# Normalising probabilities on GpSimd, and copying one of two turned probability tiles on VectorE, in a two-layer attention kernel

### What does this kernel compute?

```python
x = x + cluster_layer(_gn(x))            # layer 0: 1x1 convolutions, cosines, argmax, weighted sums
qkv = einsum('bcyx,oc->boyx', _gn(x), qkv_w) + qkv_b     # layer 1
attn = stack([einsum('bhdyx,bhdyx->bhyx', q * scale, kp[shifted by i]) for i in range(49)], axis=2)
attn = softmax(attn + bias_table, axis=2)
out = sum(attn[:, :, i] * vp[shifted by i] for i in range(49))
x = x + einsum('bcyx,oc->boyx', out, proj_w) + proj_b
```

### What was edited?

Two kinds of work move from one engine to another. The multiplication of the four probability tiles by the inverted row sums goes from VectorE to GpSimd in 109 of the 148 supersteps; it stays on VectorE where a next image exists and `g % 37` is 11 to 23. The copy of the second turned duo goes from ScalarE to VectorE in 85 of 148 supersteps; it stays on ScalarE where a next image exists and `g % 37` is 11 to 31. The first duo's copy stays on ScalarE. On VectorE the new copy comes after the first of its side jobs of the superstep, and three argmax stages now follow it, ahead of the other side jobs, where they had come after all side jobs. The inverted row sums are double-buffered. GpSimd's program is put into the order of supersteps, with a multiplication between its older pieces of work.

```diff
+def divider(g):
+    return "dve" if g < SS * (B - 1) and CHUNKS <= g % SS < MINIMA[1] else "pool"
+
+def copier(g):
+    return "act" if g < SS * (B - 1) and CHUNKS <= g % SS < MEAN1 else "dve"
...
-        rden = sb("rden", [128, 4])
+        rden = sb("rden", [128, 2, 4])
...
+        def probabilities(k):
+            p = 2 * k % PROBS
+            return prob[:, p:p + 2, :, 0:NK].rearrange("p a b n -> p (a b) n")
...
-            for img in range(B):
-                inverse_std(img, 0)
...
+            for g in range(-SS, END):
+                lay = cluster(g)
+                if lay and lay[1] == MEAN1:
+                    inverse_std(lay[0], 1)
+                if duos(g - 1) and divider(g) == "pool":
+                    k = g - 1
+                    pool.wait_ge(s_rden.sem, k + 1)
+                    four = probabilities(k)
+                    nc.gpsimd.tensor_tensor(four, four, rden[:, k % 2, :, None].broadcast_to([128, 4, NK]), ALU.mult)\
+                        .then_inc(s_norm.sem, 1)
+                if lay and lay[1] == MEAN0:
+                    inverse_std(lay[0], 0)
+                if lay and lay[1] == CENTRE:
+                    centres_and_chunks(lay[0])
+                if lay and lay[1] == CHUNKS:
+                    rest_of_chunks(lay[0])
...
-                for img, d in turned[1:2]:
-                    copy_turned(img, d)
+                if copier(g) == "act":
+                    for img, d in turned[1:2]:
+                        copy_turned(img, d)
...
+            def copy_turned(img, d):
+                m = 256 * len(DUOS[d])
+                dve.wait_ge(s_tr.sem, s_tr.at(img, d + 1))
+                nc.vector.tensor_copy(probT[:, d % 2, 0:m], psT[0:KA, 0:m]).then_inc(s_trs.sem, 1)
...
-                    if k:
-                        dve.wait_ge(s_norm.sem, k)
-                    nc.vector.reciprocal(rden[:, :], den[:, k % 2, :]).then_inc(s_rden.sem, 1)
-                    dve.wait_ge(s_rden.sem, k + 1)
-                    p = 2 * k % PROBS
-                    four = prob[:, p:p + 2, :, 0:NK].rearrange("p a b n -> p (a b) n")
-                    nc.vector.tensor_tensor(four, four, rden[:, :, None].broadcast_to([128, 4, NK]), ALU.mult).then_inc(s_norm.sem, 1)
+                    if k >= 2:
+                        dve.wait_ge(s_norm.sem, k - 1)
+                    nc.vector.reciprocal(rden[:, k % 2, :], den[:, k % 2, :]).then_inc(s_rden.sem, 1)
+                    if divider(g) == "dve":
                         dve.wait_ge(s_norm.sem, k)
+                        dve.wait_ge(s_rden.sem, k + 1)
+                        four = probabilities(k)
+                        nc.vector.tensor_tensor(four, four, rden[:, k % 2, :, None].broadcast_to([128, 4, NK]), ALU.mult)\
+                            .then_inc(s_norm.sem, 1)
...
-                for job in JOBS[g]:
-                    if emptier(job) == "dve" and job not in urgent:
-                        empty(job)
+                own = [job for job in JOBS[g] if emptier(job) == "dve" and job not in urgent]
+                for job in own[0:1]:
+                    empty(job)
+                if copier(g) == "dve":
+                    for img, d in duos(g - TURN)[1:2]:
+                        copy_turned(img, d)
+                if lay:
+                    amid_jobs(*lay)
+                for job in own[1:]:
+                    empty(job)
```

More of the change, by code:

```diff
@@ L543, in inverse_norms, with centres_and_chunks @@
                     nc.gpsimd.tensor_tensor(q, q, nhalf[0:TOK, 0:1].broadcast_to([TOK, 16]), ALU.pow).then_inc(s_root.sem, 1)
-            for img in range(B):
-                inverse_std(img, 0)
+            def centres_and_chunks(img):
                 if img == 1:
@@ L555, in _, with rest_of_chunks @@
                     chunk(img, 1)
+            def rest_of_chunks(img):
                 for c in range(2, TT):
@@ L561, in _ @@
                 inverse_norms(img, TT - 1)
-                inverse_std(img, 1)
+            for g in range(-SS, END):
[14 more added lines that the diff above has]
+                    rest_of_chunks(lay[0])
         @block.scalar
@@ L939, in before_jobs, with amid_jobs @@
                     normal_band(img, 1)
+            def amid_jobs(img, k):
+                for part in range(2):
+                    if k == MINIMA[part]:
+                        argmax(img, part, "minima")
+                    if k == FIRSTS_OF[part]:
+                        argmax(img, part, "firsts")
+                    if k == MASKS[part]:
+                        argmax(img, part, "masks")
             def after_jobs(img, k):
@@ L956, in after_jobs @@
                         argmax(img, part, "cosines")
[L957 to L962, removed]
                 if k == MEAN1 - 1:
```

### Where does the old version spend its time?

How to read it: one execution, slowest core, us unless ns; L and a number is a source line. 1 busy time by engine, 2 the same in 40 slices (tenths; PEclk the granted TensorE clock), 3 DMA queues, 4 the chain that set the end, 5 groups by cost and what they waited for, 6 DMA issues and landing times.

```text
span 1011.9 us, 28548 instructions; the slowest of 8 cores (1008.1 to 1011.9 us)
## 1 busy us (share of the span) xinstructions
PE 914.3 (90%) x10800; PEld 612.8 (61%) x10800; DVE 680.1 (67%) x2238; ACT 634.9 (63%) x2055; POOL 235.7 (23%) x169
## 2 busy tenths in 40 slices
PE   2787889999989999999999999999999999999887
PEld 1566646676665655676666655676666656666554
DVE  5574577755778687665787677756778666666662
ACT  3130368656567769666576769765577766777773
POOL 4393000267510000266610000265620000000000
PEclk8697899999999999999999999999999999999997
DMA  7112031211212222211213132201113131212310
GB/s 175 32 36 75 9 67 39 53 46 36 53 53 61 59 68 66 53 37 46 52 35 73 43 89 66 54 15 39 46 29 57 29 76 47 60 53 54 65 28 28
DMA packets 58863, 53.16 MB, mean 53 GB/s; under 512 B 10196, under 2 KB 55960, under 8 KB 58728
## 3 DMA queue, kind: packets, MB, share of 16 engines
q1 hardware_dynamic: 57380, 50.64, 21.0%
q10 hardware_dynamic: 1348, 0.71, 0.4%
HBM read 31.11 MB, written 20.28 MB: 51 GB/s over the span
## 4 chain that ended last, share of the span: by engine, by line
PE 69%; ACT 13%; DVE 8%; issue 6%; POOL 3%; DMA 1%; ACTq 0%; DVEq 0%; POOLq 0%
PE bank L1210 13%; PE bank L1037 9%; PE bank L1199 9%; PE bank L1051 8%; PE bank L1094 8%; PE bank L1176 7%; PE bank L1045 6%; ACT prob L591 4%; ACT probT L600 4%; PE bank L1152 3%; POOL nrm L543 3%; ACT sq L626 3%; DVE prob L996 1%; DVE msc L758 1%; PE bank L1121 1%
## 5 line engine op out<-in xcount | busy, mean ns | idle before, releaser
L600 ACT ACTIVATE probT<-bank 112x512 f32<-112x512 f32 (+1 forms) x296 | 173.6, 587 | 177.6 <-PE bank L1210 177.6
L591 ACT ACTIVATE prob<-msc,nmx 128x196 f32<-128x196 f32 x588 | 264.4, 452 | 24.3 <-DVE nmx L758 15.4
L758 DVE CUSTOM_DVE_ANT_0 msc<-bank,bmask 128x196 f32<-128x196 f32 x588 | 177.0, 356 | 92.9 <-PE bank L1199 91.2
L1210 PE MATMUL bank<-id_s,prob 128*112 128x128 f32 x1176 | 186.4, 281 | 26.3 <-ACT probT L600 23.6
L543 POOL TENSOR_TENSOR nrm<-nrm,nhalf 112x16 f32<-112x16 f32 x56 | 164.8, 2960 | 51.2 <-DVE nrm L935 51.2
L1210 PEld LDWEIGHTS bank<-id_s,prob 128*112 128x112 f32 x1176 | 125.3, 134 | 83.8 <-issue 62.2
L996 DVE TENSOR_TENSOR prob<-prob,rden 128x784 f32<-128x784 f32 x148 | 144.3, 975 | 5.1
L1037 PE MATMUL bank<-xband,qk_s 96*128 96x448 f32 x336 | 140.5, 542 | 0.0
L1199 PE MATMUL bank<-kpad,qwin 32*64 32x196 f32 x2352 | 132.8, 336 | 0.8 <-DVE kpad L824 0.8
L1094 PE MATMUL bank<-wq,xtok 97*112 97x288 f32 x448 | 125.5, 419 | 6.3 <-DVE xT L878 3.7
L1176 PE MATMUL bank<-probT,vring 112*32 112x64 f32 (+1 forms) x4704 | 108.5, 225 | 20.0 <-ACT probT L600 19.6
(11 more groups left out here) (132 smaller groups left out, 991.5 us busy)
## 6 DMA issues: line engine op xcount, KB each, us to landing
vring<-value_map SPq DMA_DIRECT2D x256, 73.5 KB
value_map<-vst SPq DMA_DIRECT2D x56, 168.0 KB
out<-xbuf SPq DMA_DIRECT2D x56, 168.0 KB, 2.1
xbuf<-in_x SPq DMA_DIRECT2D x12, 672.0 KB, 6.1
xbuf<-in_x SPq DMA_DIRECT2D x4, 336.0 KB, 7.7
mask_scratch<-in_table SPq DMA_DIRECT2D x48, 1.5 KB
wq<-in_w1t ACTq DMA_DIRECT2D x2, 192.0 KB
mask_scratch<-bmask SPq DMA_DIRECT2D x1, 294.0 KB
```

The source lines that it names most:

```text
L591: last = nc.scalar.activation(prob[:, n % PROBS, j, 0:NK], msc[:, n % SCORED, j, :], ACT.Exp, bias=nmx[:, n % SCORED, j:j + 1], scale=-1.0 ...
L600: nc.scalar.activation(probT[:, d % 2, 0:m], psT[0:KA, 0:m], ACT.Copy).then_inc(s_trs.sem, 1)
L758: last = nc.vector.tensor_tensor_reduce(out=msc[:, n % SCORED, j, :], in0=psS[j][:, NK * (n % 2):NK * (n % 2) + NK], in1=bmask[:, pair, :] ...
L1210: last = mm_t(psT[0:KA, 256 * j + 128 * k:256 * j + 128 * k + 128], prob[:, (STEPS * img + d) % PROBS, j, KA * k:KA * k + KA], id_s[:, :])
```

### What were the times without the change?

| | before |
|---|---|
| median of 3 runs | 1012.72 us (1012.67 to 1013.16) |
| profiled execution, its own time | 1013.74 us |
| its span, slowest core | 1011.9 us (cores 1008.1 to 1011.9) |
| TensorE matmul, busy | 914.3 us (90%) |
| VectorE, busy | 680.1 us (67%) |
| ScalarE, busy | 634.9 us (63%) |
| GpSimd, busy | 235.7 us (23%) |
| chain that ended last, by engine | PE 69%, ACT 13%, DVE 8%, issue 6%, POOL 3%, DMA 1% |

### Faster or slower?

The kernel needs nearly the same time, 0.23% less.

| | before | after |
|---|---|---|
| median | 1012.84 us (11 runs) | 1010.27 us (11 runs) |
| ratio after / before | | 0.9977, 95% interval 0.9968 to 0.9987 |
| span of the slowest core | 1011.9 us | 1008.4 us |
| PE / DVE / ACT / POOL busy | 914.3 / 680.1 / 634.9 / 235.7 us | 914.8 / 641.0 / 595.4 / 397.0 us |

A forecast was written before the change was run, and what follows sets the result against it. TensorE, busy 90% of the span in attention supersteps, was taken to set the time, losing most to waits for probT from ScalarE. Gains of 9 and 1 us less 2 us made 8 us off: 1004.7 us, range 997 to 1014 us.

The forecast's parts named there:

- the prediction's price for what the moves delay: Attention supersteps: 2 us set against the gain for later maxima and for turns that wait for GpSimd.
- a gain of 10 us: TensorE's waits for ScalarE's probT copies: 9 us back before attends and 1 us before turns.
- VectorE has more room after the trade, so the copy arrives earlier: VectorE gets 85 copies (51 us), loses 109 multiplications (106 us); the second copy leaves ScalarE's queue behind three exponents.
- 8.3 us of the attend's waits lie in the last image, three quarters of them come back: Last image, where all second copies move: 8.3 us of attend waits, three quarters counted as gain.
- About 4 us come from the other images: Attend waits outside the last image: 11.3 us, about four in ten supersteps change, say 4 us, three quarters counted.
- The second turn's wait for the first copy stays, but for 1 us: Waits before turns, 23.6 us: mostly for the first copy, which stays; 1 us gained as ScalarE is freer.
- GpSimd's multiplication takes an estimated 2.0 us and fits the 2.7 us of room: Tightest superstep: 784 elements on GpSimd, scaled from 584 ns for 224, should end before the next turn.
- The rival named in the prediction: GpSimd and VectorE slow each other: multiplication 3.5 us, some 30 short supersteps each 0.8 us late, 1027 us; slower 0.15.

### Why the gain was overestimated: what the moves cost beside layer 0, and a change of order that it left out

The prediction was a kernel 8 us faster (1004.7 us, from 1012.72 us); it became 2.6 us faster (1010.27 us, from 1012.84 us).

**The main cause.** The step that failed is the prediction's price for what the moves delay: it set 2 us against a gain of 10 us, and 7.7 us were lost in three places alone, right after the second mean of each of the next images' layer 0. The proof is the run that took both moves back in that one superstep of each image: 1003.44 us, 6.8 us below the changed kernel, with the stretch after it at its old 6.3 us and the granted clock at 1.00. In the changed kernel the three stretches were 1.05, 3.94 and 2.72 us longer. The whole account, by supersteps: the moves gain 6.6 us in the last image, and 1.9 us more there go with a higher clock at the end; a small shift of the order of VectorE's argmax stages gains 4.9 us; against these stand 7.7 us after the second mean, 2.7 us at the centres and some 0.7 us elsewhere, most of it ahead of the first scores.

**Luck.** The sum held nothing for the new order of the argmax stages. Without its 4.9 us the same account comes to some 2.6 us slower than before (an estimate from the supersteps; no run has both moves at all their places and the old order). That the kernel became faster at all is that change's doing.

**What happens there.** VectorE has to form the product of mean and inverse deviation, then normalise a band, then TensorE can project it. In the changed kernel GpSimd started a multiplication of 1.49 us 0.07 us before that product; the product took 1.44 instead of 0.15 us and ended with it. It took 1.45 us with the multiplication alone moved, and 0.15 us with the multiplication back on VectorE in that superstep. At the same time TensorE waited 1.10 us for that multiplication, which had begun 0.61 us late behind GpSimd's inverse deviation and is 0.5 us longer than on VectorE. Which of the two weighs more stays open: where the clock did not fall, TensorE waited for both in turn, 1.10 us for the probabilities and then 0.43 us for the band (before: 0.15 and 0.48 us). With the multiplication alone given back the kernel was no faster (1012.3 us): VectorE's copy then stood behind it, and TensorE waited 1.32 us for the copy. The Trainium skill, page "SBUF — State Buffer", section "SBUF: two separate sides", says that VectorE and GpSimd arbitrate for one pair of ports as an exclusive lock, held for a whole instruction, and that a VectorE operation with two SBUF inputs needs it. Here the trace agrees: a small operation waited for the end of a large one (569.94 and 569.92 us). By the same rule of the Trainium skill VectorE's maxima, with one input in PSUM, should not suffer, and they did not: 356 ns before and after. The trace does not agree everywhere: GpSimd's inverse deviation of 0.69 us has its inputs in SBUF too, and VectorE's two-input multiplication that began 0.08 us behind it in the kernel before took its usual 0.97 us. Where rule and trace differ the measurement decides; what sets the two cases apart no run shows.

**The clock.** The longer wait was not paid once. TensorE stood still for 1.10 us there, against 0.15 us before, and then had 6.8 us of half clock in one image and 3.4 us in another (mean granted clock 0.67 in the first of these stretches). In the image where the clock did not fall the stretch cost 1.05 us; where it fell, 3.94 and 2.72 us. All eight cores behaved alike in this. Without the gap (the kernel before, the argmax order alone, both moves given back there) no core's clock fell at any of the three places; with the multiplication alone given back it fell on some cores and not on others. Counted over the changed kernel and the two runs that moved or gave back the multiplication alone, it fell in 47 of the 72 such stretches (three images, eight cores). What decides that, these runs do not show.

**Step by step.**

- *VectorE has more room after the trade, so the copy arrives earlier.* True on the sum (680.1 to 641.0 us busy) and wrong as an argument. The sum says nothing of the moment. With the copy alone moved, the kernel took 1030.6 us: TensorE waited up to 3.8 us for copies that stood behind reductions and evictions for the next image, and images 1 to 3 lost 8.1, 8.6 and 6.8 us. The multiplication's move cures most of this, and no more: with both moves at all their places but the second mean, the kernel was as fast (1003.4 us) as with both in the last image only (1002.8 us).
- *8.3 us of the attend's waits lie in the last image, three quarters of them come back.* That makes 6.2 us; 6.6 us came, nearly all from the copy: with the copy alone moved the last image gained 7.5 us, its end included. The size was right. The waits account for only part of it: from the image's first scores to those of its last superstep 6.5 us were gained, and the recorded waits of attends fell from 8.5 to 4.0 us, those of turns stayed at 5.5 us; the other 2 us lie in TensorE's busy time, whose ends are modelled.
- *About 4 us come from the other images.* This term failed: nothing came from there through the copy. Over the kernel the attend's wait went from 19.6 us (ScalarE) to 13.5 us (VectorE) plus 5.1 us (ScalarE), and from 130 to 820 us it grew, from 10.3 to 13.5 us.
- *The second turn's wait for the first copy stays, but for 1 us.* Right: 23.6 us before, 21.5 us after.
- *GpSimd's multiplication takes an estimated 2.0 us and fits the 2.7 us of room.* It took 1.50 us on average, and in the last image TensorE never waited for it. It did wait for it after each second mean, 3.3 us in three pieces. By the Trainium skill, page "GPSIMD Engine Reference", section "Elementwise — side-by-side cycle accounting", a two-input addition of 2048 float32 elements takes 1.96 times VectorE's; here 1494 ns stand against 975 ns, 1.53 times, and the measurement decides.
- *2 us against the sum for later maxima and turns that wait for GpSimd.* The size was wrong by far: 7.7 us at the second mean and 2.7 us at the centres (there a product of VectorE took 2.29 instead of 0.75 us, beside GpSimd's older work, which now ran at the same moment; with the multiplication alone moved the centres cost 0.45 us per image, half of it, and the rest came only with the copy). The rival named in the prediction, that the two engines slow each other, was the right mechanism, but it was priced as late multiplications in many short supersteps. In fact it struck VectorE's small operations in the few chains where layer 0 has no slack, and the clock that fell behind the longer wait made it dearer: 4.6 of the 7.7 us lie beyond three times the 1.05 us that the stretch cost at full clock.
- *The argmax stages' new place* got no term at all. Alone it took the kernel to 1009.8 us (ratio 0.9966, against 0.9977 for the whole change, with overlapping intervals): as much as the whole change brought. Before, VectorE idled 1.61 us for a late tile with those operations still undone behind it.

### What carries over to other kernels?

When work is moved to an idle engine, look for the few short dependent chains of the other engine and ask what the moved operation will stand beside, or in front of, at that moment; busy sums over the kernel, and the wait that the move is to remove, do not show it. Take a change with several parts apart before keeping it: here one part was worth as much as the whole, and the moves did most of their harm in one superstep of 37. In an engine that runs in program order, work that is ready belongs ahead of the operation that waits for a late tile.

### What did the runs show of the hardware?

- GpSimd multiplies 128x784 float32 by a broadcast column in 1.494 us (median), against 0.975 us on VectorE; beside a VectorE operation it took up to 1.675 us.
- Copying 112x512 float32 from PSUM took 0.682 us on VectorE (mean), 0.597 us on ScalarE (median).
- A VectorE operation from SBUF to SBUF was held up by GpSimd's multiplication out of all proportion to its own length: 0.15 us became 1.44 us, and two band normalisations together went from 0.93 to 2.08 us in the superstep after. VectorE's copies from PSUM that began during such a multiplication kept their 0.68 us.
- GpSimd's roots did not do this: 15 of VectorE's multiplications in the kernel before began during one of its roots of 2.96 us, and took 0.974 to 0.977 us like the others.
- Gaps of TensorE of 1.1 to 2.05 us were followed, in most cases and not in all, by 3.4 to 6.8 us of half clock, and cost up to 2.9 us beyond the gap itself. After the second mean, with gaps of 1.1 to 1.3 us, it was 47 of 72 stretches.
